# Attention tiles: pairs ahead of the turned scores, weights read from PSUM, another order in the step

### What does this kernel compute?

```python
alpha = einsum('ehd,hd->eh', h_src, a_src) + einsum('ehd,hd->eh', h_dst, a_dst)
enc = relu(edge_attr @ edge_W.T + edge_b).reshape(-1, H, D)
alpha = alpha + sum(enc * h_dst, axis=-1)
alpha = where(alpha >= 0, alpha, 0.2 * alpha)
amax = segment_max(alpha, dst)
ex = exp(alpha - amax[dst])
attn = ex / maximum(segment_sum(ex, dst)[dst], 1e-10)
out = segment_sum(h_src * attn[..., None], dst) + bias
```

### Which lines change?

TensorE works on two pairs before it turns the scores of the batch before, and turns the weights back in the middle of the second quad's sums, after it has waited for both weightings of the batch before. ScalarE's order follows. VectorE does both weightings of a batch one after the other, ahead of the second pair's product, reads the weights from ps_b in PSUM, where it read ScalarE's copy in SBUF, and builds the one-hot matrices with scalar_tensor_tensor (add 0.0, then compare) in place of tensor_tensor. ScalarE still copies the weights into SBUF, as the sums need them there.

```diff
--- before.py
+++ after.py
@@ -1638,6 +1638,7 @@
         ps_h = g.ps(name + "_h", [P, 4, 512], ctx=ctx)
         ps_sum = g.ps(name + "_sum", [P, 2, 512], ctx=ctx)
         ps_b = g.ps(name + "_b", [P, 512], ctx=ctx)
+        back = ps_b[:, P:2 * P].rearrange("p (a t h) -> p a t h", a=2, t=B)
         with nc.Block() as block:
             @block.sync
             def _(sp):
@@ -1743,6 +1744,8 @@
 
                     pe.wait_ge(raised, i + 1)
                     pe.wait_ge(tops_cut, i + 1)
+                    if i >= 1:
+                        pe.wait_ge(weighed, QUADS * i)
                     for a in range(2):
                         end = pe.transpose(ps_b[:, P + B * H * a:P + B * H * (a + 1)], back64[:, a, :], g.ident[0:B * H, 0:B * H])
                     end.then_inc(back_turned, 1)
@@ -1764,15 +1767,24 @@
                         _, blocks = nc.values_load_multi_w_load_instructions(
                             g.tile_block[0:1, B * s:B * (s + 1)], engines=[mybir.EngineType.PE], min_val=0, max_val=NB - 1,
                             skip_runtime_bounds_check_because="a count of 24 comparisons")
-                    for j in range(PAIRS):
-                        if s < BATCHES:
-                            front(PAIRS * s + j, blocks)
-                        if j == 0 and 1 <= s <= BATCHES:
-                            turn_scores(s - 1)
-                        if j == 2 and 1 <= s <= BATCHES:
-                            turn_back(s - 1)
-                        if s >= 3:
-                            sums(QUADS * (s - 3) + j // 2, j % 2)
+                    if s < BATCHES:
+                        front(PAIRS * s, blocks)
+                        front(PAIRS * s + 1, blocks)
+                    if 1 <= s <= BATCHES:
+                        turn_scores(s - 1)
+                    if s >= 3:
+                        sums(QUADS * (s - 3), 0)
+                        sums(QUADS * (s - 3), 1)
+                    if s < BATCHES:
+                        front(PAIRS * s + 2, blocks)
+                    if s >= 3:
+                        sums(QUADS * (s - 3) + 1, 0)
+                    if 1 <= s <= BATCHES:
+                        turn_back(s - 1)
+                    if s >= 3:
+                        sums(QUADS * (s - 3) + 1, 1)
+                    if s < BATCHES:
+                        front(PAIRS * s + 3, blocks)
 
                 pe.wait_ge(ends_got.sem, ends_got.at(64))
                 pe.wait_ge(parts_in, QUADS * BATCHES)
@@ -1826,9 +1838,8 @@
                     for k in range(QUADS * i, QUADS * (i + 1)):
                         if k >= PARTS:
                             act.wait_ge(summed, 4 * (k - PARTS + 1))
-                        both = ps_b[:, P:2 * P].rearrange("p (a t h) -> p a t h", a=2, t=B)
                         act.copy(part[:, k % PARTS, :, D:W].rearrange("p t (a h) -> p a t h", a=2),
-                                 both[:, :, 4 * (k % 2):4 * (k % 2) + 4, :]).then_inc(parts_in, 1)
+                                 back[:, :, 4 * (k % 2):4 * (k % 2) + 4, :]).then_inc(parts_in, 1)
 
                 def evict(k, half):
 
@@ -1840,15 +1851,25 @@
                         act.copy(state[:, i % 2, t % B, :], ps_sum[:, t % 2, 0:W]).then_inc(evicted, 1)
 
                 for s in range(BATCHES + 3):
-                    for j in range(PAIRS):
-                        if s < BATCHES:
-                            positive(PAIRS * s + j)
-                        if j == 1 and 1 <= s <= BATCHES:
-                            raise_scores(s - 1)
-                        if j == 3 and 1 <= s <= BATCHES:
-                            send_parts(s - 1)
-                        if s >= 3:
-                            evict(QUADS * (s - 3) + j // 2, j % 2)
+                    if s < BATCHES:
+                        positive(PAIRS * s)
+                        positive(PAIRS * s + 1)
+                    if s >= 3:
+                        evict(QUADS * (s - 3), 0)
+                    if 1 <= s <= BATCHES:
+                        raise_scores(s - 1)
+                    if s >= 3:
+                        evict(QUADS * (s - 3), 1)
+                    if s < BATCHES:
+                        positive(PAIRS * s + 2)
+                    if s >= 3:
+                        evict(QUADS * (s - 3) + 1, 0)
+                    if 1 <= s <= BATCHES:
+                        send_parts(s - 1)
+                    if s >= 3:
+                        evict(QUADS * (s - 3) + 1, 1)
+                    if s < BATCHES:
+                        positive(PAIRS * s + 3)
 
                 act.wait_ge(ends_turned, 1)
                 for k in range(2):
@@ -1936,18 +1957,21 @@
 
                 def weigh(k):
 
-                    dve.wait_ge(parts_in, k + 1)
+                    dve.wait_ge(parts_in, QUADS * (k // QUADS + 1))
                     p = part[:, k % PARTS, :, :]
                     dve.tensor_tensor(p[:, :, 0:D].rearrange("p t (h l) -> p t h l", h=H),
                                       by_head(at_src[:, slots(4 * k, 4), 0:A])[:, :, :, 0:HD],
-                                      p[:, :, D:A].unsqueeze(3).broadcast_to([P, 4, H, HD]), ALU.mult).then_inc(weighed, 1)
+                                      back[:, 0, 4 * (k % 2):4 * (k % 2) + 4, :].unsqueeze(3)
+                                      .broadcast_to([P, 4, H, HD]), ALU.mult).then_inc(weighed, 1)
 
                 def build_hot(k):
 
                     if k >= 4:
                         dve.wait_ge(summed, 4 * (k - 3))
-                    dve.tensor_tensor(hot[:, k % 4, :, :], g.tile_node[:, 4 * k:4 * k + 4].unsqueeze(2).broadcast_to([P, 4, P]),
-                                      g.ramp[:].unsqueeze(1).broadcast_to([P, 4, P]), ALU.is_equal).then_inc(hot_built, 1)
+                    dve.scalar_tensor_tensor(out=hot[:, k % 4, :, :], in0=g.ramp[:].unsqueeze(1).broadcast_to([P, 4, P]),
+                                             scalar=0.0,
+                                             in1=g.tile_node[:, 4 * k:4 * k + 4].unsqueeze(2).broadcast_to([P, 4, P]),
+                                             op0=ALU.add, op1=ALU.is_equal).then_inc(hot_built, 1)
 
                 build_spread(0)
                 for s in range(BATCHES + 2):
@@ -1963,20 +1987,19 @@
                         build_hot(QUADS * (s - 2))
                     if last:
                         argue(s - 1)
+                        cut_tops(s - 1)
+                    if old:
+                        weigh(QUADS * (s - 2))
+                        weigh(QUADS * (s - 2) + 1)
                     if new:
                         product(PAIRS * s + 1)
                         reduce_quad(QUADS * s)
-                    if last:
-                        cut_tops(s - 1)
                     if s + 1 < BATCHES:
                         build_spread(s + 1)
-                    if old:
-                        weigh(QUADS * (s - 2))
                     if new:
                         product(PAIRS * s + 2)
                     if old:
                         build_hot(QUADS * (s - 2) + 1)
-                        weigh(QUADS * (s - 2) + 1)
                     if new:
                         product(PAIRS * s + 3)
                         reduce_quad(QUADS * s + 1)
```

### What does the profiler show before the change?

One profiled execution on the slowest core, in us unless ns is written; L12 is line 12 of the kernel. 1 busy time (PEld: TensorE's weight loads), 2 busy tenths in 40 slices (PEclk: granted clock), 3 DMA queues, 4 the chain that ended last, 5 costly groups with the idle time before them and its releaser, 6 DMA issues. The chain is left out here.

```text
span 3661.9 us, 36263 instructions
## 1 busy us (share of the span) xinstructions
PE 1915.8 (52%) x10027; PEld 1454.5 (40%) x10027; DVE 1670.7 (46%) x3659; ACT 788.2 (22%) x2278; POOL 2063.8 (56%) x2054
## 2 busy tenths in 40 slices
PE   3460003900003640000459999468888786359995
PEld 3230002400002320000359999345555454259995
DVE  4334444343335543333840000468888786542123
ACT  2113431100000200000213333224444443011110
POOL 2777775777776777776502222067777775313331
PEclk9555556555556555555669999779999998569997
DMA  4666665576664476666131223357676665234434
GB/s 116 200 207 208 204 203 175 181 225 210 206 203 160 147 250 203 205 209 207 52 136 36 82 89 98 94 170 214 194 210 201 200 199 172 65 117 158 127 97 131
DMA packets 261328, 600.50 MB, mean 164 GB/s; under 512 B 54656, under 2 KB 147165, under 8 KB 261071
## 3 DMA queue, kind: packets, MB, share of 16 engines
q0 software_dynamic: 94688, 260.18, 24.8%
q1 hardware_dynamic: 141500, 313.51, 23.7%
q10 hardware_dynamic: 25011, 25.36, 2.9%
HBM read 341.66 MB, written 258.21 MB: 164 GB/s over the span
## 5 line engine op out<-in xcount | busy, mean ns | idle before, releaser
L1297 POOL DMA_INDIRECT sb_layer_state<-dram_table,sb_src_at x1176 | 1148.4, 977 | 438.8 <-issue 438.5
L1335 DVE SCALAR_TENSOR_TENSOR sb_layer_state<-sb_layer_state,sb_keep_neg 128x256 f32<-128x256 f32 x1173 | 570.0, 486 | 915.8 <-DMA sb_layer_state<-dram_table,sb_src_at 839.3
L1682 POOL DMA_INDIRECT sb_att_at_src<-dram_head_table,sb_tile_src x416 | 501.4, 1205 | 260.0 <-issue 202.4
L2480 PEld LDWEIGHTS ps_L_ffn_h<-sb_new,sb_L_ffn_w_in 128*128 128x128 f32 x3840 | 451.3, 193 | 9.6 <-issue 1.9
L2480 PE MATMUL ps_L_ffn_h<-sb_new,sb_L_ffn_w_in 128*128 128x128 f32 x3840 | 452.5, 277 | 2.4 <-ACT sb_new L2524 2.4
L1434 PE MATMUL ps_layer_y<-sb_ident,sb_layer_state 128*128 128x128 f32 x6 | 2.1, 448 | 839.3 <-DVE sb_layer_state L1335 839.3
L2630 POOL DMA_INDIRECT dram_L_ffn_rows_out<-sb_new,sb_L_ffn_place x120 | 118.0, 983 | 493.7 <-DVE sb_new L2577 282.3
L1434 PEld LDWEIGHTS ps_layer_y<-sb_ident,sb_layer_state 128*128 128x128 f32 x6 | 0.9, 204 | 840.4 <-DVE sb_layer_state L1335 840.4
L2492 PE MATMUL ps_L_ffn_o<-sb_L_ffn_w_out,sb_new 128*128 128x256 f32 x1408 | 323.5, 380 | 0.0
L2492 PEld LDWEIGHTS ps_L_ffn_o<-sb_L_ffn_w_out,sb_new 128*128 128x128 f32 x1408 | 258.6, 190 | 30.0
L1730 PE MATMUL ps_att_h<-sb_att_rows,sb_att_spread 128*128 x832 | 259.3, 438 | 0.3 <-DVE sb_att_prod L1889 0.3
(11 more groups left out here) (390 smaller groups left out, 2881.3 us busy)
## 6 DMA issues: line engine op xcount, KB each, us to landing
dram_states<-sb_layer_state SPq DMA_DIRECT2D x165, 896.0 KB, 4.4
dram_head_states<-sb_cur SPq DMA_DIRECT2D x52, 1088.0 KB, 5.7
sb_L_ffn_w_in<-in_L_ffn_w_dram SPq DMA_DIRECT2D x38, 512.0 KB
sb_layer_state<-dram_table,sb_src_at POOLq DMA_INDIRECT x1176, 3.1
sb_att_nodes<-dram_tile_nodes SPq DMA_DIRECT2D x52, 256.0 KB, 6.7
sb_L_ffn_w_in<-in_L_ffn_W_dram SPq DMA_DIRECT2D x11, 1024.0 KB
sb_L_ffn_w_out<-in_L_ffn_W_dram SPq DMA_DIRECT2D x11, 1024.0 KB
sb_L_ffn_w_out<-in_L_ffn_w_dram SPq DMA_DIRECT2D x19, 512.0 KB
```

The costliest lines, as they stand in the source:

```text
L1297: pool.indirect_dma_start(out=state[:, c % U, :], out_offset=None, in_=table, in_offset=bass.IndirectOffsetOnAxis(ap=g.src_at[:, c:c + 1], ...
L1335: dve.scalar_tensor_tensor(out=state[:, c % U, :], in0=state[:, (c - 1) % U, :], scalar=g.keep_neg[:, c:c + 1], in1=state[:, c % U, :], op ...
L1682: pool.indirect_dma_start(out=at_src[:, t % SLOTS, :], out_offset=None, in_=table, in_offset=bass.IndirectOffsetOnAxis(ap=g.tile_src[:, t: ...
L2480: last = pe.matmul(ps_h[:, s, (j * HC + c) * P:(j * HC + c + 1) * P], w_in[:, k, j, half, c * P:(c + 1) * P], row_t[:, s, half * P:(half + ...
```

### What were the times without the change?

| | |
|---|---|
| median of 3 runs | 3662.85 us (3660.28 to 3663.81) |
| the profiled execution: its time, its span | 3663.92 us, 3661.9 us |
| attention loop, products of the first to the last pair | 2411.0 to 3073.5 us |
| 2500 to 2628 us: TensorE, VectorE, ScalarE, GpSimd busy | 108.39, 109.00, 57.21, 98.38 us of 128 |
| granted TensorE clock and DMA share in the same stretch | 0.93, 0.69 |
| gather of the pooling layers, L1297, mean | 977 ns |
| scalar_tensor_tensor of the pooling layers, L1335, 128x256 f32, mean | 486 ns |
| product L1889, 128x528 f32 out of PSUM and SBUF, mean | 699 ns |
| weighting L1941, 128x1024 f32, mean | 1210 ns |
| one-hot build L1949, 128x512 f32, mean | 667 ns |
| eviction L1840, 128x272 f32, mean | 385 ns |

### Did it help?

Run time went down by 2.8%.

| | before | after |
|---|---|---|
| median | 3661.66 us (3660.28 to 3663.81, 4 runs) | 3561.36 us (3555.57 to 3565.26, 4 runs) |
| profiled execution, span | 3661.9 us | 3553.7 us |
| products of the attention loop, first to last start | 2411.0 to 3073.5 us | 2413.7 to 2969.1 us |

The ratio is 0.9723 (95% interval 0.9711 to 0.9735), 100.3 us less. The loop's products take 662.5 us before and 555.4 us after, 107.1 us less, against 108.2 us between the two spans: the gain lies in the attention loop.

The account below looks back on a forecast made before the run. No single engine was taken as full, GpSimd's gathers as closest; afterwards VectorE's floor of 11.0 us a batch remained. With 11.55 us a batch, 52 x (12.96 - 11.55) = 73 us gave 3590 us, range 3562 to 3632.

Parts of the forecast that it names:

- Gathers of about 1.0 us: GpSimd in the attention loop: gathers fall from 1,195 ns to about 1.0 us, some 10.2 us a batch.
- the batch after the change: Attention loop, 52 batches: one batch of eight tiles falls from 12.96 to 11.55 us, 73 us in all.
- a floor: VectorE's own work in a batch: 11.0 us, from one undisturbed batch of 11.79 us with about 0.8 us of waits.
- a growth: VectorE's one-hot build may grow from 0.67 to at most 0.83 us, 0.3 us a batch.
- an allowance: Some waits stay in a batch, as TensorE sometimes drops to half clock; 0.25 us or so.
- a hole: TensorE's wait for the scores, 80.9 us or 2 us a batch, filled by two pairs ahead of the turned scores.
- The one-hot build in another form: VectorE's build by scalar_tensor_tensor shortens gathers beside it, as in the pooling layers (977 ns), toward about 1.0 us.
- Moving both weightings early: VectorE's weightings in the attention loop: moved early, they help GpSimd's 43.8 us of waits to mostly go.

Follow-up runs that it names:

- VectorE's side alone: The changed kernel with TensorE's and ScalarE's loops put back as before, keeping TensorE's wait for the weightings ahead of turning back: 3560.66 us, ratio 0.975.

### Why was the prediction wrong?

**The direction and the place were right.** A gain in the attention loop, all of it on the path, was forecast and came. Forecast were 73 us and 3590 us, with a lower bound of 3562 us; measured were 100.3 us and 3561.36 us. Gathers of about 1.0 us were forecast, and they took 1.049 us.

**The main cause.** The weighting, a 1.2 us multiplication that runs twice a batch, read both of its inputs from SBUF, and a GpSimd gather that started beside it took 1.5 to 2.05 us, and 2.82 us where another instruction stood just ahead. With the weights read from PSUM the gathers run beside it at 0.95 us. Shown by a single operand: the changed kernel with the weights read from SBUF again took 3664.96 us (ratio to before 1.0027), 103.6 us more than the changed kernel, with gathers of 1313 ns and a batch of 12.90 instead of 10.81 us. The prediction named this and saw GpSimd as the engine that came closest to full.

**The term that was mis-sized is the batch after the change.** It was put at 11.55 us and is 10.83. It was made of a floor, a growth and an allowance. A floor of VectorE's work of 11.0 us, taken from one quiet batch of 11.79 us less 0.8 us of waits: it is 10.83 us. A growth of the one-hot build by up to 0.3 us a batch, extrapolated from a shorter instruction of another stage: it grew from 667 to 669 ns. And 0.25 us or so for waits that stay and for clock falls: VectorE lost nothing to either, it was busy 125.94 of 128 us, and TensorE's granted clock was 1.00 from 2500 to 2900 us. 52 x (11.55 - 10.83) = 37 us is more than the 27 us by which the gain was missed. By the same reckoning the gain would be 52 x (12.96 - 10.83) = 110.8 us. The loop gave 107.1 us, as not all of its steps are full and like the mean, and the medians differ by 100.3 us where the two profiled executions differ by 108.2. So the sum had an error of the other sign, of 10 us, that hid part of the miss.

**Behind the allowance stood a step that failed.** The prediction took TensorE's 2 us wait for the scores as a hole that two pairs ahead of the turned scores would fill, and kept an allowance for falls of the clock as if they would go on. With TensorE's and ScalarE's new order alone the kernel took 3667.9 us, slower than before by 0.2 to 0.5%; with all but that order it took 3560.66 us, the whole gain. The order alone did cut VectorE's waits for TensorE's products, from 35.4 to 9.9 us in 400 us, but VectorE's waits for gathers grew from 17.1 to 57.2 us: as long as the gathers are stretched, time saved at TensorE is lost to them. The longest waits were results of late gathers. In the trace before, a gather of 2.82 us and one of 2.05 us led to a wait of VectorE of 4.65 us, an idle TensorE for 5.94 us, and matmuls at the lower clock behind it. The shorter ones were not: in batches in which VectorE waited for no gather TensorE still waited 1.3 to 1.9 us for the scores, and after one such wait, of 1.61 us, the granted clock was 0.50 as well. They too shrank, to 0.4 us or less after the change and as a rule to 0.7 us with VectorE's side alone. Which of VectorE's changes did that, the earlier weightings or the gathers that are in time, wasn't separated.

**The one-hot build in another form was credited with shorter gathers, and brings none.** Back in tensor_tensor, in the changed kernel, the time was 3560.43 us. In the changed kernel a gather beside the scalar_tensor_tensor build still took 1.55 us, against 1.59 us beside the tensor_tensor build before. The evidence for it, gathers of 977 ns beside scalar_tensor_tensor in the pooling layers, was a mean over 1176 gathers. Some 810 of them started beside none of these instructions and took 0.95 us in the mean; the 366 that started beside one took 1.03 us.

**Moving both weightings early was priced too low.** It was taken as a help for GpSimd's waits. In fact it is what the PSUM operand needs: with the weights from PSUM and every instruction in its old place the kernel took 3923.53 us, since TensorE waited 5.5 us a batch to write the weights' tile again and VectorE 5.9 us a batch for TensorE. With the weightings moved early and TensorE's order as before it took 3560.66 us.

**What bounds it now.** With one more VectorE instruction of 0.41 us a batch the changed kernel took 16.4 us longer, near the 52 x 0.34 us that it adds to a batch. In that kernel GpSimd waited for VectorE; the gathers are off the path.

### What carries over to other kernels?

Where GpSimd issues gathers beside wide VectorE instructions, look at the gathers' durations one by one, not at their mean: one that ends a fixed time behind a VectorE instruction with two SBUF inputs tells that an operand moved to PSUM may be worth more than any reordering. When several engines wait for each other in turn, follow one stumble from its first long instruction before giving each wait a price of its own, and then a quiet batch, as the two can differ in what starts them; here the largest waits of three engines hung together, and the small ones did not need a late gather. And an operand that moves into a shared PSUM tile brings a wait on whoever writes the tile next, so its reader has to move early in the same change.

### What did the runs show of the hardware?

- A gather's issue took 0.95 us by itself. When it was held up by a VectorE instruction with two SBUF inputs, it ended 0.82 to 0.83 us behind that instruction: 2701.09 + 1.59 = 2702.68 us before, beside a build that ended at 2701.85; 2702.39 + 1.55 = 2703.94 us after, beside one that ended at 2703.12. With the weights read from SBUF and the build and the weightings close together, one gather was held over all of them, 4.22 us. Not every row of instructions held it so: before the change a gather that started at 2586.99 us beside a spread build took 1.02 us and ended at 2588.01, 0.81 us behind the build's end, although a weighting had followed at once and ran until 2588.33. What decides between the two isn't shown. Beside VectorE's two-input instructions that read one input from PSUM, the weighting after the change and the product, gathers took 0.94 to 0.96 us. The Trainium skill, page "GPSIMD Engine Reference", section "Key points", names VectorE instructions with two SBUF inputs as a source of this contention; the traces agree for both forms, tensor_tensor (0.66 us of build, 1.59 us of gather) and scalar_tensor_tensor (0.66 and 1.55 us).
- The same batch can come with stretched gathers or with short ones: after the change the mean gather is 1049 ns with no waits of GpSimd but those to issue, and 8 x (1.049 + 0.305) = 10.83 us fills VectorE's batch exactly. The kernel with tensor_tensor builds has gathers of 964 ns, 36.1 us of waits in 400 us, and the same batch. A GpSimd without idle time was here no sign that it set the pace.
- TensorE's granted clock was 0.92 to 0.93 (between 1.2 GHz at 0.5 and 2.4 GHz at 1.00) while its idle stretches reached 6.3 us, and it was 0.50 after some as short as 1.61 us. It was 1.00 with waits of at most 0.4 us, at 123 of 128 us busy. In the kernel with VectorE's side alone TensorE waited up to 1.8 us and the clock was 1.00 too, so the length of one idle stretch did not decide it by itself.
